# Four output banks, two turning banks and staggered loads at the start; token tile by token tile at the end

**Profiler page.** How to read it: one execution, slowest core, us unless ns; L and a number is a source line. 1 busy time by engine, 2 the same in 40 slices (tenths; PEclk the granted TensorE clock), 3 DMA queues, 4 the chain that set the end, 5 groups by cost and what they waited for, 6 DMA issues and landing times.

```text
span 2903.3 us, 39204 instructions; the slowest of 8 cores (2886.2 to 2903.3 us)
## 1 busy us (share of the span) xinstructions
PE 2705.7 (93%) x13600; PEld 1294.1 (45%) x13600; DVE 1380.0 (48%) x1920; ACT 1113.5 (38%) x1329; POOL 198.2 (7%) x376
## 2 busy tenths in 40 slices
PE   3589999998998879999999999999999999999995
PEld 2245455553454444444444444444444444444442
DVE  4548788887576768885501213511213421113331
ACT  4557777776476778880001210001210001220001
POOL 0001111111000011210000000000000000000000
PEclk9899999999999999999999999999999999999998
DMA  7447888889588799995545675445754444754443
GB/s 192 100 75 146 160 161 162 162 169 193 159 236 240 214 225 225 222 244 190 179 155 174 215 239 185 151 153 161 231 181 153 153 152 147 230 167 153 153 152 102
DMA packets 175469, 512.42 MB, mean 176 GB/s; under 512 B 11312, under 2 KB 27696, under 8 KB 165552
## 3 DMA queue, kind: packets, MB, share of 16 engines
q0 software_dynamic: 53568, 192.96, 30.7%
q1 hardware_dynamic: 114800, 266.62, 28.8%
q10 hardware_dynamic: 6912, 50.33, 5.7%
HBM read 486.80 MB, written 115.34 MB: 207 GB/s over the span
## 4 chain that ended last, share of the span: by engine, by line
PE 83%; DVE 5%; ACT 4%; DMA 4%; issue 3%; ACTq 0%; DVEq 0%; POOL 0%; SPq 0%; POOLq 0%
PE pall L531 30%; PE pall L514 25%; PE pall L391 14%; PE pall L461 7%; PE pall L342 2%; DVE arena L558 1%; DMA arena<-xn 1%; DVE arena L561 1%; ACT arena L798 1%; PE pall L379 1%; ACT arena L804 1%; DMA arena<-qvs 1%; DMA arena<-wo 1%; ACT arena L824 1%; PE pall L356 1%
## 5 line engine op out<-in xcount | busy, mean ns | idle before, releaser
L514 PE MATMUL pall<-arena 128*128 128x512 bf16 x4096 | 895.5, 379 | 16.3 <-DVE arena L561 16.1
L531 PE MATMUL pall<-arena 128*128 128x512 bf16 x4096 | 885.3, 379 | 1.4 <-DVE arena L754 1.4
L514 PEld LDWEIGHTS pall<-arena 128*128 128x128 bf16 x4096 | 397.7, 98 | 505.0 <-issue 35.7
L531 PEld LDWEIGHTS pall<-arena 128*128 128x128 bf16 x4096 | 400.4, 98 | 484.0 <-issue 1.9
L391 PE MATMUL pall<-arena 128*128 128x512 bf16 x2048 | 499.5, 386 | 50.6 <-ACT arena L839 22.4
L754 DVE TENSOR_TENSOR arena<-arena 128x512 bf16<-128x512 bf16 x256 | 108.4, 424 | 568.5 <-ACT arena L1005 568.5
L1019 ACT CAST arena<-pall 128x512 bf16<-128x512 f32 x64 | 37.5, 586 | 851.9 <-DVE small L774 851.9
L1005 ACT ACTIVATE arena<-pall 128x512 bf16<-128x512 f32 x256 | 152.0, 594 | 527.7 <-PE pall L514 527.4
L391 PEld LDWEIGHTS pall<-arena 128*128 128x128 bf16 x2048 | 196.7, 99 | 265.2 <-issue 64.4
L798 ACT ACTIVATE arena<-arena 128x2048 bf16<-128x2048 bf16 x128 | 245.4, 1917 | 32.8 <-DMA arena<-w1t 14.4
L804 ACT ACTIVATE arena<-arena 128x2048 bf16<-128x2048 bf16 x128 | 245.3, 1917 | 16.2 <-issue 11.0
(11 more groups left out here) (68 smaller groups left out, 1517.2 us busy)
## 6 DMA issues: line engine op xcount, KB each, us to landing
arena<-w2s SPq DMA_DIRECT2D x128, 1024.0 KB, 5.1
arena<-w1s SPq DMA_DIRECT2D x98, 1024.0 KB, 5.2
arena<-xn ACTq DMA_DIRECT2D x32, 1024.0 KB, 9.2
arena<-w2t POOLq DMA_DIRECT2D x64, 512.0 KB, 8.6
w2s<-arena POOLq DMA_DIRECT2D x64, 512.0 KB, 4.1
arena<-w1t POOLq DMA_DIRECT2D x64, 512.0 KB, 17.4
w1s<-arena POOLq DMA_DIRECT2D x64, 512.0 KB, 18.3
x2s<-arena ACTq DMA_DIRECT2D x16, 1024.0 KB, 6.1
```

The source lines that it names most:

```text
L514: h = pe.matmul(b, w[:, o:o + P], x3[:, :, k, :], start=(k == 0), stop=(k == NK - 1))
L531: h = pe.matmul(b, h2[:, o:o + P], w[:, :, k8, :], start=(k == 0), stop=(k == NM - 1))
```

**Old kernel.**

| what, core 3 (the slowest) | value |
|---|---|
| time of the profiled execution | 2904.79 us |
| span of its slowest core | 2903.3 us (8 cores: 2886.2 to 2903.3) |
| TensorE busy | 2705.7 us, 93% |
| VectorE, ScalarE busy | 1380.0 us (48%), 1113.5 us (38%) |
| TensorE busy in 40 to 160 us | 73.4 of 120 us, granted clock 0.74 to 0.91 |
| attention outputs 0 to 11 | from 52.1 to 165.2 us |
| ScalarE, one apply of the norm to a tile (L824) | 2.10 us, load issue behind it 0.33 us |
| ScalarE, copy of a turned piece (L834), of a fold (L839) | 0.59, 0.59 us |
| ScalarE, square (L856), norm root (L846, L850), tile root (L810, L812) | 0.60; 0.60, 0.63; 0.30, 0.20 us |
| VectorE, copy of a turned piece (L591), statistics of a tile (L579) | 0.69, 2.47 us |
| last matmul ends | 2872.4 us, 30.9 us before the end of the span |
| 512 KB stored from SBUF earlier in the kernel, issue to landing | 4.1 us |

**Task.**

```python
# x: (8, 2048, 2048); W_q, W_kv, W_o: (2048, 2048); W_fc: (8192, 2048); W_proj: (2048, 8192); 16 heads of 128
def attn(x):
    q, kv = (x @ W_q.T), (x @ W_kv.T)            # reshaped to (B, S, 16, 128)
    qf, kvf = l2_normalize(fft(q)), l2_normalize(fft(kv))   # over the last axis
    kvf = cumsum(kvf, axis=1)                    # over the tokens
    return ifft(qf * kvf).real @ W_o.T
def ffn(x):
    h = square(relu(x @ ternary(W_fc).T))        # ternary: groups of 64 weights, scale = mean |w|
    return rms_norm(h) @ ternary(W_proj).T
x = x + layernorm(attn(layernorm(x)))
x = x + layernorm(ffn(layernorm(x)))
```

**Patch.** Attention outputs 0 to 15 take turns on four PSUM banks instead of three, and the turned pieces of x on two instead of three. ScalarE copies three of the four pieces of a tile instead of two. On VectorE the copy now comes before the statistics and the shift of later tiles; on ScalarE the copy comes before the root and apply of later tiles, the norm's reciprocal root before the copy of pieces 2 and 3, and the square before the apply. The loads of x tiles 2 and 3 wait for tiles 0 and 1, the first weight load for x tile 1, the second for the third normed tile. In the last group, the last quarter is run token tile by token tile, over all 8 chunks; four of the chunks are loaded ahead into SBUF that the turned x no longer needs, and each tile's closing norm, addition and store follow at once.

```diff
--- before.py
+++ after.py
@@ -29,7 +29,7 @@
 WRING, ABRING = 6, 4
-TBANKS = (3, 4, 7)
+TBANKS = (4, 7)
 NORM_BANK, FOLD_BANK, TERN_BANK, SUM_BANK = 5, 6, 7, 7
 H4D = (0, 6, 12, 16)
 BB = (6, 3, 4, 0, 5, 1, 2)
@@ -39,7 +39,7 @@
 def a_bank(o):
-    return o % 3 if o < 16 else o % 5
+    return o % 4 if o < 16 else o % 5
 def f_bank(f):
...
@@ -299,6 +300,7 @@
         rt = [bf(120, T), bf(121, T), bf(203, T)]
         ring = [bf(o, 4096) for o in (138, 122, 130, 194)]
+        ringe = [bf(64 + 8 * i, 4096) for i in range(4)]
         h4, acc = bf(186, 2048), f32(190, T)
         hilo = [bf(192, T), bf(193, T)]
@@ -334,8 +336,8 @@
                 if p:
                     pe.wait_ge(s_tsop, p)
                 else:
-                    pe.wait_ge(s_trD, 32)
-                    pe.wait_ge(s_trA, 32)
+                    pe.wait_ge(s_trD, 16)
+                    pe.wait_ge(s_trA, 48)
                 j = 2 * p % ABRING
                 pair = tabs[:, j * 2048:(j + 2) * 2048].rearrange("p (t k q) -> p t k q", t=2, q=P)
                 for k in range(NK):
@@ -363,11 +365,15 @@
                     return
                 pe.wait_ge(s_x1, i + 1)
                 n = 4 * i + c
-                if n >= 3:
-                    pe.wait_ge((s_trD, s_trA)[(n - 3) % 2], (n - 3) // 2 + 1)
+                v = n - 2
+                if v >= 0:
+                    if v % 4 == 0:
+                        pe.wait_ge(s_trD, v // 4 + 1)
+                    else:
+                        pe.wait_ge(s_trA, v // 4 * 3 + v % 4)
                 for b in range(4):
                     k = 4 * c + b
-                    h = pe.matmul(bk(TBANKS[n % 3])[:, b * P:(b + 1) * P], x1[i % 2][:, k * P:(k + 1) * P],
+                    h = pe.matmul(bk(TBANKS[n % 2])[:, b * P:(b + 1) * P], x1[i % 2][:, k * P:(k + 1) * P],
                                   c_id, start=True, stop=True)
                 h.then_inc(s_tr, 1)
...
@@ -515,7 +521,7 @@
                     h.then_inc(s_f, 1)
                     if fc_turn(g, s):
                         x3_turn(*fc_turn(g, s))
-                for d in range(4):
+                for d in range(4 if g < 3 else 3):
                     for kc in range(8):
                         w = chunk_wait(g, 32 + 8 * d + kc).rearrange("p (r k j) -> p r k j", r=4, j=P)
                         for tt in range(4):
@@ -536,6 +542,24 @@
                         if d == 3 and kc == 4:
                             h2_sums(g)
+            for tt in range(4):
+                u = 80 * 3 + 64 + 12 + tt
+                b = ffn_bank(u)
+                for kc in range(8):
+                    if kc >= 4:
+                        pe.wait_ge(s_che[kc - 4], NDMA)
+                        w = ringe[kc - 4]
+                    else:
+                        w = chunk_wait(3, 56 + kc)
+                    w = w.rearrange("p (r k j) -> p r k j", r=4, j=P)
+                    for k8 in range(8):
+                        k = 8 * kc + k8
+                        o = k * T + tt * P
+                        h = pe.matmul(b, h2[:, o:o + P], w[:, :, k8, :], start=(k == 0), stop=(k == NM - 1))
+                h.then_inc(s_f, 1)
+                if tt == 0:
+                    h2_sums(3)
+
         def vector_program(ve):
             def tern(i):
@@ -584,11 +608,11 @@
                 nmr(i, ln1, mv1[i % 2], r1[i % 2], nm1[i % 2])
             def x1_copy(i):
-                for c in (0, 2):
+                for c in (0,):
                     n = 4 * i + c
                     ve.wait_ge(s_tr, n + 1)
                     dst = x1T[i // 4].rearrange("p (k t) -> p k t", t=T)[:, 4 * c:4 * c + 4, i % 4 * P:(i % 4 + 1) * P]
-                    ve.tensor_copy(dst, bk(TBANKS[n % 3]).rearrange("p (k t) -> p k t", t=P)).then_inc(s_trD, 1)
+                    ve.tensor_copy(dst, bk(TBANKS[n % 2]).rearrange("p (k t) -> p k t", t=P)).then_inc(s_trD, 1)
             def k_step(n):
@@ -634,17 +658,17 @@
                 if i is None:
                     return
+                x1_copy(i)
+                if i + 2 < NTT:
+                    ln1_nmr(i + 2)
                 if i + 3 < NTT:
                     ln1_stats(i + 3)
-                if i + 2 < NTT:
-                    ln1_nmr(i + 2)
-                x1_copy(i)
             ln1_stats(0)
+            ln1_nmr(0)
             ln1_stats(1)
-            ln1_nmr(0)
+            ln1_nmr(1)
             ln1_stats(2)
-            ln1_nmr(1)
             for i in range(4):
                 ln1_tile(i)
             ve.wait_ge(s_const, 2 * NDMA)
@@ -716,6 +740,18 @@
                 ve.scalar_tensor_tensor(nm4[j], mv4[j][:, 0:1], -1.0, r4[j], op0=ALU.mult,
                                         op1=ALU.mult).then_inc(s_nm4, 1)
                 ln4_out(i)
+
+            def ln4_end(tt):
+                ln4_shift(12 + tt)
+                ve.wait_ge(s_r4, 13 + tt)
+                ve.scalar_tensor_tensor(nm4[tt], mv4[tt][:, 0:1], -1.0, r4[tt], op0=ALU.mult,
+                                        op1=ALU.mult).then_inc(s_nm4, 1)
+                ve.wait_ge(s_fr, 316 + tt + 1)
+                for c in range(2):
+                    cs = slice(c * 1024, (c + 1) * 1024)
+                    ve.wait_ge(s_x2p, 12 + 2 * tt + c + 1)
+                    ve.scalar_tensor_tensor(x2e[tt][:, cs], gb[tt][:, cs], r4[tt], x2e[tt][:, cs], op0=ALU.mult,
+                                            op1=ALU.add).then_inc(s_out, 1)
             def h4_add(g, c):
@@ -772,20 +808,8 @@
                         if g and d == 0:
                             ve.wait_ge(s_mv4, 4 * g)
                         ve.bn_stats(st4[tt][:, 6 * d:6 * d + 6], bk(FB[u % 6])).then_inc(s_b4, 1)
-            for tt in range(4):
-                ln4_shift(12 + tt)
-            for tt in range(4):
-                ve.wait_ge(s_r4, 13 + tt)
-                ve.scalar_tensor_tensor(nm4[tt], mv4[tt][:, 0:1], -1.0, r4[tt], op0=ALU.mult,
-                                        op1=ALU.mult).then_inc(s_nm4, 1)
-            for tt in range(4):
-                ve.wait_ge(s_x2p, 13 + tt)
-                if tt == 0:
-                    ve.wait_ge(s_fr, 320)
-                for c in range(2):
-                    cs = slice(c * 1024, (c + 1) * 1024)
-                    ve.scalar_tensor_tensor(x2e[tt][:, cs], gb[tt][:, cs], r4[tt], x2e[tt][:, cs], op0=ALU.mult,
-                                            op1=ALU.add).then_inc(s_out, 1)
+                        if g == 3 and d == 3:
+                            ln4_end(tt)
         def scalar_program(se):
@@ -826,12 +850,11 @@
                     se.wait_ge(s_x1, i + 1)
                     x_load(i + 4)
-            def x1_copy(i):
-                for c in (1, 3):
+            def x1_copy(i, c):
                     n = 4 * i + c
                     se.wait_ge(s_tr, n + 1)
                     dst = x1T[i // 4].rearrange("p (k t) -> p k t", t=T)[:, 4 * c:4 * c + 4, i % 4 * P:(i % 4 + 1) * P]
-                    se.copy(dst, bk(TBANKS[n % 3]).rearrange("p (k t) -> p k t", t=P)).then_inc(s_trA, 1)
+                    se.copy(dst, bk(TBANKS[n % 2]).rearrange("p (k t) -> p k t", t=P)).then_inc(s_trA, 1)
             def fold_copy(f):
                 part, kp = f // 8, f % 8
@@ -857,23 +880,24 @@
             for i in range(4):
+                if i >= 2:
+                    se.wait_ge(s_xl[i - 2], NDMA)
                 x_load(i)
             se.wait_ge(s_const, 2 * NDMA)
             def ln1_tile(i):
-                if i is None:
-                    return
+                for c in (1, 2, 3):
+                    x1_copy(i, c)
+                if i + 2 < NTT:
+                    ln1_apply(i + 2)
                 if i + 3 < NTT:
                     ln1_root(i + 3)
-                x1_copy(i)
-                if i + 2 < NTT:
-                    ln1_apply(i + 2)
             ln1_root(0)
+            ln1_apply(0)
             ln1_root(1)
-            ln1_apply(0)
+            ln1_apply(1)
             ln1_root(2)
-            ln1_apply(1)
             ln1_tile(0)
             ln1_tile(1)
             for f in range(8):
@@ -881,18 +905,36 @@
             ln1_tile(2)
             ln1_tile(3)
             for n in range(NSTEP):
-                ln1_tile(a_tile(2 * n))
+                i = a_tile(2 * n)
+                if i is not None:
+                    x1_copy(i, 1)
                 if n:
                     norm_rsqrt(n - 1)
+                if i is not None:
+                    x1_copy(i, 2)
+                    x1_copy(i, 3)
                 square(2 * n)
+                if i is not None:
+                    if i + 2 < NTT:
+                        ln1_apply(i + 2)
+                    if i + 3 < NTT:
+                        ln1_root(i + 3)
                 if a_folds(n):
                     fold_copy(a_folds(n)[0])
                 tern_abs(a_slot(n))
                 if n == 0:
                     for f in range(8, 12):
                         fold_copy(f)
```

(51 more changed lines are left out.)

**Predicted.** The prediction took TensorE's idle time in the first 165 us and the 31 us after the last matmul to decide. Gains of 10 + 16 + 16 = 42 us of 2905.6 gave 2864 us, range 2848 to 2884.

**Outcome.** Run time went down by 1.4%.

The kernel takes 2865.26 us (median of four executions) against 2903.3 us before in the same comparison. The ratio is 0.9864, 95% interval [0.9828, 0.9899], which is 39.5 us of 2905.6. The prediction was 2864 us.

The account below looks back on a forecast made before the run.

Parts of the forecast that it names:

- the bounds of gain: First 165 us and 31 us after the last matmul decide; between them TensorE is nearly always busy, so savings reach the end.
- the start: Before attention output 0: copying tile 3 ahead of tile 6's statistics on VectorE gains 10 us.
- the attention steps: Outputs 0 to 11: ScalarE sets the pace at about 7 us each, 95 to 100 us instead of 113, gaining 16 us.
- the end: After the last matmul: tile by tile, only one tile's work, store and close remain, 15 us instead of 31, gaining 16.
- the wait for the root behind the apply: Outputs 0 to 11: every second one waits some 5.4 us for VectorE's scaling, behind ScalarE's norm tile apply; 23.3 us summed.
- the fourth output bank: Outputs 0 to 11: with the reciprocal root ahead of the apply, it takes away most of 23.3 us of waits.
- the first output: Output 0 begins near 42 us instead of 52.1, as the last load in front of it becomes tile 5's; 10 us gained.
- The way to slower: Attention outputs: turns wait for the copy two back, 13 us each instead of 9.4, kernel 2923 us; chance of slower 0.02.

**Why the prediction was right, and which of its steps were not.**

**The time, the bounds of gain, and the places were right.** 42 us were forecast, as 10 + 16 + 16 for the start, the attention steps and the end; the traces give 4.3 + 21.8 + 11.8 = 37.9 us at these three places, of which 36.7 reach the mean end of the cores, and the slowest core gains 39.5 us. That the sum came so close is in part luck: one term was 5.8 us too small, and the two others were 5.7 and 4.2 us too large.

**The main cause: ScalarE's order.** Most of the gain comes from ScalarE making the norm's reciprocal root and the square ahead of two copies, the 2.1 us apply of a later tile and its root. With these two alone put back behind that work, the kernel takes 26 us more than after, out of the 27 us that the start gained in all; with the whole old order on both engines it takes 36 us more. With only the other half of the old order (statistics and tile root first) it takes 4.6 us more, which the intervals don't tell from zero. The prediction had named the wait for the root behind the apply as the one that held every second output, and that was right. The kernel before shows the loop, core 3, timeline:

```profile
103.02 2.10 ACT L824 ACTIVATE arena<-arena,small 128x2048 bf16<-128x2048 f32 x1
105.68 0.60 ACT L846 ACTIVATE arena<-pall 128x512 f32<-128x512 f32 x1 [0.57 <-ACT arena L824]
...
107.10 1.29 DVE L615 TENSOR_TENSOR arena<-pall,arena 128x512 bf16<-128x512 f32 x2 [4.95 <-ACT arena L850]
107.94 1.86 PE L391 MATMUL pall<-arena 128*128 128x512 bf16 x4 [5.50 <-DVE arena L615]
...
111.48 2.46 DVE L579 BATCH_NORM_STATS2 small<-arena 128x6 f32<-128x512 f32 x4
...
114.53 0.29 ACT L810 ACTIVATE small<-small,cm 128x1 f32<-128x1 f32 x1 [7.04 <-DVE small L572]
115.02 1.19 ACT L834 CAST arena<-pall 128x512 bf16<-128x512 f32 x2
...
115.16 0.38 PE L370 MATMUL pall<-cb,arena 128*128 128x128 bf16 x4 [1.28 <-DVE arena L591]
```

Apply, norm root, scaling on VectorE, products, statistics of a later tile, tile root, copies: they run one after the other, and VectorE, TensorE and ScalarE in turn stand idle for 5 to 7 us. After, in the same stretch of core 4, the norm root comes before the apply, and VectorE finds it ready:

```profile
104.77 0.60 ACT L869 ACTIVATE arena<-pall 128x512 f32<-128x512 f32 x1
...
107.49 2.10 ACT L848 ACTIVATE arena<-arena,small 128x2048 bf16<-128x2048 f32 x1
...
107.87 1.28 DVE L624 TENSOR_TENSOR arena<-pall,arena 128x512 f32<-128x512 f32 x2
```

What makes order so dear is that an instruction that waits holds all behind it. The Trainium skill says so too ("PSUM — Partial Sum Buffer", section "Engine vs sequencer instructions": the queues of ScalarE, VectorE and GpSimd are strict first in, first out). The trace agrees: the 7.04 us wait above is for one tile's statistics, and the copies that TensorE needed stood behind it.

VectorE does not find the root ready in every step: over 47 to 165 us it waits 19.2 us for roots after, against 21.0 us before. What has changed is what TensorE waits for. Before, its attention matmuls waited 23.3 us for VectorE's scaling and its norm matmul 4.4 us for the square. With root and square put back, the norm matmul waited 14.5 us for the square and no output waited for the scaling; after, the first wait is 0.6 us and the second is gone. That points to the square as what holds a kernel with four output banks, and to the scaling as what held the one with three, but root and square were not moved one by one.

**Wrong step: the fourth output bank.** The prediction let the fourth bank and the early root together take the bank waits away. With three output and three turning banks and all else as after, two executions took 2861.9 and 2865.2 us, no more than after's 2862.0 to 2867.2. The waits of outputs for their bank come back at 12.3 us, but the turns' waits for VectorE's copies, 12.4 us with two turning banks, fall to 1.6 us (40 to 170 us). And four output banks with two turning banks under the old order brought nothing: 2900.5 us with the new end in it, the last turned piece 7.5 us later than before. So with the new order either use of the banks costs about the same waits. A fourth output bank without the loss of a turning bank was not tried.

**Mis-sized term: the attention steps, 16 us forecast, 21.8 measured.** Outputs 0 to 11 take 90.9 us (46.1 to 137.0), 7.6 us each; 95 to 100 us were forecast from ScalarE's work of about 7 us an output plus waits. ScalarE was busy only 69% of the time from 40 to 140 us, about 5.2 us an output. The forecast's items sum to 6.6 us and were called 7. They put an apply with its load issue (2.5 us) into every output, but by the kernel's program only ten of the twelve have an apply and only six a load. They also count instructions one after the other: from 47 to 137 us ScalarE's durations sum to 66.1 us, but it is busy for 60.9, as back-to-back instructions overlap a little. So ScalarE is the busiest engine after TensorE, but not full. TensorE still waits 12.4 us for VectorE's copies of turned pieces and 9.0 us for ScalarE's fold copies; which of these sets the pace was not tried. Part of the gain is the clock, which the forecast had no term for: from the start of output 0 to the last turned piece TensorE is idle 15.1 us less and busy 7.1 us less for nearly the same work, at a granted clock of 0.92 instead of 0.85.

**Mis-sized term: the first output, 10 us forecast, 4.3 measured.** The forecast expected output 0 at 42 us, with the copy of tile 3 no longer behind the statistics of tile 6; it starts at 46.1. VectorE's part came as forecast: the copy of tile 3 now runs at 42.7 us, ahead of the statistics of tile 6. What was missed is ScalarE's queue. Timeline of after, core 4:

```profile
31.93 2.47 DVE L603 BATCH_NORM_STATS2 small<-arena 128x6 f32<-128x512 f32 x4 [3.19 <-DMA arena<-xn]
...
35.40 0.29 ACT L834 ACTIVATE small<-small,cm 128x1 f32<-128x1 f32 x1 [3.04 <-DVE small L596]
...
35.89 3.99 ACT L862 CAST arena<-pall 128x512 bf16<-128x512 f32 x8
36.60 2.05 PE L358 MATMUL pall<-cb,arena 128*128 128x128 bf16 x16 [5.21 <-ACT arena L862]
...
44.83 1.05 ACT L857 CAST arena<-pall 128x512 bf16<-128x512 f32 x2
...
47.33 1.49 PE L397 MATMUL pall<-arena 128*128 128x512 bf16 x3 [1.20 <-ACT arena L857]
```

The load of tile 4 lands at 31.9 us; its root stands ahead of the eight fold copies on ScalarE, so TensorE's second half of the folds begins only at 36.6 us, and tiles 2 and 3 are turned after it. In the kernel before the fold copies began at 38.5 us (core 3), behind the apply of tile 3, so the change brought them forward by only 2.6 us (35.9 on core 4). Then the apply of tile 4 and the root of tile 5 stand on ScalarE ahead of its copies of tile 3 (44.83), and output 0 needs those copies. That a root and an apply placed further back would give the rest is argued from these rows and was not tried. The stagger of the loads is not what helped or hindered: without it output 0 starts at 46.4 us, and the kernel takes 2866.1 us.

**Mis-sized term: the end, 16 us forecast, 12 measured.** The new end alone on the kernel before took 12.5 us off (2890.2 us). The work behind the last matmul was sized well, 6.5 us against 6. The error is in the 14.5 us from the last store's issue to the end of the span, which the prediction took for drain. Only 5.7 us of it moved data (the stores were through by 2894.5 us); the other 8.8 us are a close in which nothing runs, and after has 8.4 us of the same. The forecast left 15 us behind the last matmul: 6 for the work, 5 for the last store, and so only 4 for the close. On core 4 it is 18.4 us from the end of the last matmul, with 3.0 us for the last store and 8.4 for the close; from the start of the last matmul, as a mean of all cores, it is 19.0 us.

**The way to slower did not come.** The prediction named one: with two turning banks and three of four copies on ScalarE, each turn would wait for the copy two back, outputs would take 13 us and the kernel 2923 us. The turns do wait, but outputs take 7.6 us. They wait 12.4 us for VectorE's one copy and only 2.8 us for ScalarE's three. Under the old order this use of banks and engines does cost: there, in spite of a fourth output bank, the last turned piece came 7.5 us later than with three turning banks and the copies shared evenly.

**What to carry to other kernels.**

When several engines wait on each other in a loop while each is half idle, look first at the order of instructions on the engine in the middle of the chain: what another engine waits for goes ahead of a long operation whose result is wanted only later. A further PSUM bank is worth trying only after that; here, taken from another use, it moved some 11 us from one wait to another. At the end of a kernel, subtract the quiet close from what looks like drain before pricing it: work that is finished piece by piece behind the last matmul saves the computing and the stores of all pieces but the last, and nothing of the close.

**What the runs showed of the hardware.**

- From the last byte of the stores to the end of the span 8.8 us pass before and 8.4 us after, with all engines and the DMA queues idle. Read in steps of 0.5 us it is 8.5 to 9.0 us on all 8 cores before and 8.5 us on all 8 after and with the new end alone. The Trainium skill ("Runtime: NRT & Kernel Launch", section "The ~15µs preamble/postamble breakdown") lists stages after the kernel that sum to about 5 us; no row here tells whether they are the same, and the measured 8.4 to 8.8 us decide.
- The stores of 512 KB took 3.1 us from issue to landing (median) when two went at a time (core 4 after), and 5.7 us (median) when eight were issued at 1.2 us apart (core 3 before).
- Under the old order with four output banks TensorE's granted clock from 60 to 160 us was 0.64 to 0.92 in stretches of 20 us; with the new order and three output banks it was 0.80 to 1.00 from 60 to 140 us. In the timeline a wait of TensorE of some microseconds (5.50 us at 107.94 us before) is followed by matmuls at the lower of the two levels, 1.2 GHz, where four of them take about 1.9 us instead of about 1.0. This fits the Trainium skill ("TensorE: Matmul & The Clock Gate", section "What's actually happening": the array runs at 1.2 GHz until activity releases it to 2.4 GHz), and it makes waits of TensorE cost more than their length: with the norm root and the square put back, the stretch from output 0 to the last turned piece was 22.4 us longer than after on core 4 (113.1 against 90.7 us), 11.5 us of it idle time of TensorE and 10.9 us busy time, at a granted clock of 0.82 instead of 0.92.
